# Audio tower, 16 clips on one core: the turns of each engine's threads written out in a table, with a possible change of turn at every wait

## The chip, the cores and the metric

One Trainium2 chip, one core of it. The time is device microseconds of one launch. Three runs of the kernel before took 862.12, 856.47 and 860.31 us; their median is 860.31 us.

## The reference

The input is x, 16 clips of 256 rows of 192 numbers. Five blocks follow each other; all weights are inputs.

```
h = L0_tok(x)                                   # attention of 12 heads, queries max-pooled 2:1 -> 128 rows a clip
h = h + L0_attn(layernorm(h))                   # linear attention with 64 random features, then its own layer norm
h = h + L0_ffn(layernorm(h))                    # 3 experts of 192-768-192 (gelu); each clip uses its best one
h = h + L1_attn(layernorm(h))                   # selective scan over the 128 rows
h = h + L1_ffn(layernorm(h))                    # 192-128-192-192 (relu) and a layer norm

# L0_ffn:  scores = softmax(mean(x, rows) @ Wg.T); one expert (the largest score) times its score
# L1_attn: delta = softplus(x @ W_delta.T + bias)
#          h_t = exp(delta*A) * h_{t-1} + (exp(delta*A) - 1)/(delta*A) * delta * B_t * x_t ;  y_t = sum_n h_t * C_t
#          with 192 channels of 16 states, B_t and C_t each x @ (192 -> 3072)
```

## The kernel before, in words

The clips are worked off in four groups (`G = 4`) of four clips (`GB = 4`). What a group goes through is cut into three **threads**:

- **attention** (A below): the projections of queries, keys and values, scores, softmax (`t_p`), weighted values (`t_o`, `t_ot`), the output projection and `h`.
- **middle** (M): layer norm (`ln_*`), transposes into `x_h`/`x_l`/`x_d`/`x_e` (split operands: a product that needs more digits than fp16 is summed from five fp16 products, L855 to L859), the linear attention (random features L1079, L1106, L1115 and DVE L1493 to L1513, projection and its evacuation L1528, its layer norm, `h` at L1541), then the gate (`m_*`, the chosen expert `m_idx` L1574), the experts (up L855 to L859 with expert weights `w_h`, gelu on ACT L741 and L742, down L1162, `h` at DVE L1584), and last the delta of the scan (products, z at DVE L1595, exp and ln on ACT L758 to L763, `s_dt` at L1601).
- **scan** (S): `NT = 24` tiles of 128x512. A tile is two products on PE (B and C, each L855 to L859 with `sw_*` weights and 512 columns), exp of delta*A on ACT (L773, L782), the weighing on POOL (L550), then on DVE the scan's input (L1613), the scan itself (L1622) and the product with C (L1629), and the sum over states. In groups 0 and 1 that sum is a POOL addition (L543) and the B and C products each have one PSUM bank; in groups 2 and 3 it is done by PE, the scan's input lies in PSUM and each product has two banks. After the tiles comes the scan's tail (`kn_*`, the last feed-forward, L1647 to L1685, the store).

Time is cut into six **stages**. In stage s the kernel works on attention of group s, middle of group s-1 and scan of group s-2, so stages 0 and 5 hold one thread alone, stages 2 and 3 hold three, and stage 4 holds middle and scan. In stages 0 and 1 a fourth thread, **setup** (W), splits the weights that arrive by DMA into fp16 parts, on ACT (L591, L593) and DVE (L1344, L1347).

There is no scheduler at run time: each engine executes one fixed list of instructions, and waits at semaphores. Each engine's block has its own generators `attention(g)`, `middle(g)`, `scan(g)` and `setup(s)`, which emit instructions and `yield` between pieces. `program` (L284) interleaves them. Every thread has a list of assumed durations of its pieces (`T_TIMES`, `M_TIMES`, `S_TIMES`) and a span of the stage (`T_SPAN` and so on); a piece's due time is its share of the stage, and the pieces of all threads are emitted by due time. The lists are the same for all engines, so piece k of a thread stands at about the same share of the stage on PE, DVE, ACT and POOL. A piece may hold several waits: the three evacuations of the features (L1493) are one piece on DVE, each with its own wait for PE, and so are the whole projection of a layer and all 16 weighted values of a clip.

The changed functions touch nearly every line of the program, since a `yield` is added at every wait; what they compute and what they wait for stays. The one that decides the order is this one:

```
for s in range(G + 2):
    ...
    order = sorted((a + (z - a) * sum(times[:k]) / sum(times), t, k)
                   for t, (_, times, (a, z)) in enumerate(threads) for k in range(len(times)))
    for _, t, _ in order:
        next(threads[t][0])
```

The steps of the scan on DVE (L1613 is the first's instruction, L1629 the second's), with the waits that the prediction speaks of:

```
def tile_bx(g, i):
    wait(e, s_bps, g, i + 1)                      # PE: the B product of tile i
    wait(e, s_wxs, g, i + 1)                      # POOL: the weighing of tile i (L550)
    ...
def tile_product(g, k):
    wait(e, s_hs, g, k + 1)                       # the scan of tile k (L1622)
    wait(e, s_cps, g, k + 1)                      # PE: the C product of tile k
    ...
```

## Time and profile before

| | |
|---|---|
| runs | 862.12, 856.47, 860.31 us (median 860.31) |
| profiled execution | 858.25 us, its span 856.5 us |
| mean granted clock of TensorE | 0.900 |
| PE busy | 694.8 us (81%), 4642 instructions |
| DVE busy | 611.2 us (71%), 1158 instructions |
| ACT busy | 391.6 us (46%) |
| POOL busy | 323.4 us (38%) |
| DMA | 19.6 MB, mean 23 GB/s |

PE is TensorE's matmuls and PEld its weight loads, which run beside them; DVE is VectorE, ACT ScalarE, POOL GpSimd. The span is from the first to the last instruction of the profiled execution. Busy time is summed over instructions; matmuls are pipelined and their ends are modelled. A granted clock of 1 is the full one. The releaser of a wait is inferred from the semaphore events, and is the last of several.

### The profile page before, as it was taken

Reading aid. Unit: us, or ns where it says so; the run is one execution under the profiler, and the core shown is the slowest. Engines: PE = TensorE matmul, PEld = TensorE weight load, DVE = VectorE, ACT = ScalarE, POOL = GpSimd, SP = SyncE. Lnnn points to the kernel's source line nnn. Section 1 sums busy time; section 2 is a strip of 40 time slices with the busy share of each in tenths; the row PEclk is TensorE's granted clock in tenths of the full one; section 3 lists DMA queues with packets and bytes.
Section 4 is the critical chain, followed back from the end, with each engine's and each line's share of the span. In section 5 each row is a group of like instructions: output and inputs, shape, how many; then the busy total and the mean of one; then the engine's idle time right before and its main releaser. Section 6 shows DMA issues by size and latency. Waiting matters only on the chain.

```text
span 856.5 us, 13019 instructions
## 1 busy us (share of the span) xinstructions
PE 694.8 (81%) x4642; PEld 472.1 (55%) x4642; DVE 611.2 (71%) x1158; ACT 391.6 (46%) x664; POOL 323.4 (38%) x388
## 2 busy tenths in 40 slices
PE   3866599787689996799689996789599978949984
PEld 1655458676345773477245763467256745824542
DVE  3477565865687778966787778976784698449994
ACT  3266464354747432436646432436645234274531
POOL 5022122131256855532366845431314232125431
PEclk9978599679899996999799986999899898988996
DMA  6023320200000000000000000000000000000000
GB/s 193 33 103 109 124 73 15 74 14 1 1 13 1 13 1 13 1 13 2 19 13 1 14 2 0 1 2 1 20 1 1 1 1 1 2 19 1 1 1 18
DMA packets 8943, 19.60 MB, mean 23 GB/s; under 512 B 2057, under 2 KB 4777, under 8 KB 8113
## 3 DMA queue, kind: packets, MB, share of 16 engines
q1 hardware_dynamic: 7152, 15.63, 5.2%
q10 hardware_dynamic: 1728, 3.15, 1.3%
q8 instruction: 39, 0.64, 0.3%
q14 instruction: 24, 0.19, 0.1%
HBM read 17.20 MB, written 1.57 MB: 22 GB/s over the span
## 4 chain that ended last, share of the span: by engine, by line
PE 46%; DVE 31%; issue 9%; ACT 7%; POOL 5%; DMA 1%; DVEq 0%; SPq 0%; POOLq 0%; ACTq 0%
DVE scan_arena L1622 6%; PE ps L855 5%; PE ps L859 4%; PE ps L858 4%; PE ps L856 4%; PE ps L857 4%; PE ps L1162 4%; PE ps L1115 3%; PE ps L1091 3%; PE ps L1079 2%; DVE scan_arena L1613 2%; DVE t_mx L1429 2%; PE ps L930 2%; DVE ps L1613 2%; POOL scan_arena L550 2%
## 5 line engine op out<-in xcount | busy, mean ns | idle before, releaser
L550 POOL TENSOR_TENSOR scan_arena<-scan_arena,s_x 128x512 f32<-128x512 f32 x96 | 123.4, 1286 | 163.9 <-ACT scan_arena L782 163.9
L855 PE MATMUL ps<-x_h,sw_h 128*128 128x512 f16 x192 | 79.2, 412 | 65.5 <-DVE scan_arena L1629 26.1
L773 ACT ACTIVATE scan_arena<-s_dt,a_all 128x512 f32<-128x512 f32 x96 | 68.5, 717 | 82.4 <-DVE scan_arena L1622 82.3
L1622 DVE TENSOR_TENSOR_SCAN scan_arena<-scan_arena 128x512 f32<-128x512 f32 x48 | 79.7, 1659 | 1.6
L543 POOL TENSOR_TENSOR scan_arena<-scan_arena 128x512 f32<-128x512 f32 x44 | 73.4, 1667 | 16.3 <-DVE scan_arena L1629 16.2
L856 PE MATMUL ps<-x_l,sw_h 128*128 128x512 f16 x192 | 78.5, 409 | 0.0
L857 PE MATMUL ps<-x_h,sw_l 128*128 128x512 f16 x192 | 78.3, 408 | 0.0
L858 PE MATMUL ps<-x_d,sw_d 128*128 128x512 f16 x192 | 77.7, 405 | 0.0
L859 PE MATMUL ps<-x_e,sw_d 128*128 128x512 f16 x192 | 77.6, 404 | 0.0
L855 PEld LDWEIGHTS ps<-x_h,sw_h 128*128 128x128 f16 x192 | 20.7, 108 | 93.8 <-DVE scan_arena L1613 34.4
L1629 DVE SCALAR_TENSOR_TENSOR scan_arena<-ps,scan_arena 128x512 f32<-128x512 f32 x96 | 65.9, 687 | 4.7 <-PE ps L859 2.5
L463 POOL TENSOR_TENSOR ln_rs<-ln_ve,minus_half 128x4 f32<-128x4 f32 x16 | 16.6, 1040 | 127.2 <-DVE ln_ve L1379 127.2
L782 ACT ACTIVATE scan_arena<-scan_arena 128x512 f32<-128x512 f32 x96 | 59.6, 625 | 1.4
L1622 DVE TENSOR_TENSOR_SCAN scan_arena<-scan_arena,ps 128x512 f32<-128x512 f32 x48 | 58.6, 1220 | 1.6
L639 ACT ACTIVATE t_p<-t_p 128x512 f32<-128x512 f32 x48 | 30.1, 627 | 59.2 <-DVE t_p L1433 59.0
L453 POOL TENSOR_TENSOR t_qm<-t_qa,halfmask 128x512 f32<-128x512 f32 x16 | 16.6, 1039 | 82.3 <-DVE t_qa L1398 82.3
L1429 DVE TENSOR_REDUCE t_mx<-ps 128x4 f32<-128x512 f32 x48 | 32.7, 680 | 19.7 <-PE ps L930 19.1
L1613 DVE SCALAR_TENSOR_TENSOR ps<-ps,ra_all,scan_arena 128x512 f32<-128x512 f32 x48 | 36.0, 750 | 11.6 <-PE ps L859 6.6
L1414 DVE TENSOR_TENSOR t_p<-ps,t_p 128x512 f16<-128x512 f32 x48 | 32.5, 681 | 15.7 <-ACT t_p L649 15.6
L569 POOL TENSOR_TENSOR kn_rs<-kn_ve,minus_half 128x4 f32<-128x4 f32 x8 | 8.5, 1062 | 82.8 <-DVE kn_ve L1369 82.8
L1613 DVE SCALAR_TENSOR_TENSOR scan_arena<-ps,ra_all,scan_arena 128x512 f32<-128x512 f32 x48 | 35.5, 739 | 5.5 <-POOL scan_arena L550 5.5
L953 PE MATMUL ps<-ident,t_p 128*128 128x128 f32 x192 | 33.1, 301 | 5.8 <-DVE t_p L1433 3.3
(299 smaller groups left out, 1868.2 us busy)
## 6 DMA issues: line engine op xcount, KB each, us to landing
scan_arena<-in_w_scan_dram SPq DMA_DIRECT2D x5, 1280.0 KB
x_raw<-in_x_t_dram ACTq DMA_DIRECT2D x12, 256.0 KB, 2.6
scan_arena<-in_w_exp_dram SPq DMA_DIRECT2D x3, 768.0 KB
w<-in_w_dram SPq DMA_DIRECT2D x1, 1728.0 KB
out_dram<-scan_arena SPq DMA_DIRECT2D x8, 192.0 KB, 2.0
scan_arena<-in_w_att_dram SPq DMA_DIRECT2D x1, 1152.0 KB
...
```

The costliest lines, as they stand in the source:

```text
L543: tt(s_acc[:, half, :], s_acc[:, half, :], s_h[:, k % NH, :], ALU.add).then_inc(s_sum.sem, 1)
L550: tt(s_w[:, i % NW, :], s_w[:, i % NW, :], s_x[:, i // N1, :], ALU.mult).then_inc(s_wxs.sem, 1)
L773: act(s_a[:, i % NA_, :], s_dt[:, i // N1, :], ACT.Exp, scale=a_all[:, i:i + 1]).then_inc(s_as.sem, 1)
L782: act(s_w[:, i % NW, :], s_a[:, i % NA_, :], ACT.Copy, bias=-1.0).then_inc(s_ws.sem, 1)
L855: mm(o, a[0], b[0], start=True, stop=False)
L856: mm(o, a[0], b[1], start=False, stop=False)
L857: mm(o, a[1], b[0], start=False, stop=False)
L858: mm(o, a[2], b[2], start=False, stop=False)
L859: return mm(o, a[3], b[3], start=False, stop=True)
L1613: stt(out=scan_in(g, i), in0=o, scalar=ra_all[:, i:i + 1], in1=w, op0=ALU.mult, op1=ALU.mult).then_inc(s_bx.sem, 1)
L1622: e.tensor_tensor_scan(s_h[:, i % NH, :], s_a[:, i % NA_, :], scan_in(g, i), 0.0, ALU.mult, ALU.add).then_inc(s_hs.sem, 1)
L1629: stt(out=st, in0=bank(scan_bank(g, k, 1)), scalar=1.0 / WS, in1=st, op0=ALU.mult, op1=ALU.mult).then_inc(s_pr.sem, 1)
```

## The change

`program` gets the name of its engine and a table. `ORDER[engine][stage]` is a string of turns: `A2 M2 A` is two pieces of attention, two of middle, one of attention. The lists of assumed durations and the spans are gone, each engine has an order of its own, and a `yield` stands ahead of every wait (or group of waits that guards one instruction), so that the thread can change there. The order within a thread, the stages, all instructions of PE, DVE and POOL, their operands, tiles and semaphores stay. On ACT the number of table loads in the list falls from 23 to 21, since those depend on what stands next to each other. In setup a chunk's two activations on ACT are one piece now.

```diff
-        T_TIMES = [3, 2, 2] + GB * [3, 3, 3, 3, 3, 3, 3] + [2, 2]
-        M_TIMES = ([3.9, 5.2, 6.5, 4, 5, 3.5, 2, 2, 2, 2, 4, 4, 4, 4, 5]
-                   + [5, 4, 3.9, 2.6, 3.9, 3.9, 3.9, 6, 3, 6, 5, 5, 5, 5, 4.8, 3.6, 7.2, 3.6, 7.2])
-        SETUP_SPAN, LATE_SPAN = (0.04, 0.94), (0.1, 1)
-        T_SPAN, M_SPAN, S_SPAN = (0, 0.97), (0, 1), (0, 0.99)
-        S_TIMES = 2 * NT * [1.3] + [3, 4, 2, 3, 4, 4, 3, 2, 3]
...
+        ORDER = {
+            'POOL': [
+                'A20',
+                'M2 A4 M A2 M A4 M3 A6 M2',
+                'M2 S3 A S A S3 A S16 A S A M A M S2 A S2 A S5 A2 S4 M3 S A S A S5 A S4 A3 S2 M2 S',
...
+        def program(engine, attention, middle, scan, setup=None):
+
+            for s, turns in enumerate(ORDER[engine]):
+                running = {}
                 if s < G:
-                    threads.append((attention(s), T_TIMES, T_SPAN))
+                    running['A'] = attention(s)
...
-                order = sorted((a + (z - a) * sum(times[:k]) / sum(times), t, k) for t, (_, times, (a, z)) in enumerate(threads)
-                               for k in range(len(times)))
-                for _, t, _ in order:
-                    next(threads[t][0])
+                for thread in running.values():
+                    next(thread, None)
+                for turn in turns.split():
+                    for _ in range(int(turn[1:] or 1)):
+                        next(running[turn[0]], None)
```

A piece before and after, on POOL (the same is done in every generator of every engine):

```diff
             def queries(g, b):
 
+                yield
                 if b:
                     wait(e, t_s, g, b)
                 wait(e, t_qmax, g, 2 * b + 1)
...
+                yield
                 wait(e, t_qmax, g, 2 * b + 2)
```

Three places of the lists. First the end of stage 1 on **ACT**. L591 and L593 are setup, L741 and L742 are the gelus of two experts' up products, L639 is attention's exp. Before:

```order
L591 ACTIVATE sw_h<-scan_arena 128x1280
L741 ACTIVATE arena<-ps 128x512
L742 ACTIVATE arena<-ps 128x256
L639 ACT_TABLE_LOAD
L639 ACTIVATE t_p<-t_p 128x512
L741 ACT_TABLE_LOAD
L741 ACTIVATE arena<-ps 128x512
L742 ACTIVATE arena<-ps 128x256
L593 ACTIVATE sw_d<-scan_arena 128x1280
L639 ACT_TABLE_LOAD
L639 ACTIVATE t_p<-t_p 128x512 x2
```

After, with the lines of the changed kernel (L619 was L593, L751 and L752 were L741 and L742, L668 was L639, L680 keeps a transposed tile and L652 evacuates values, both of attention):

```order
L619 ACTIVATE sw_d<-scan_arena 128x1280
L680 ACTIVATE t_p<-ps 128x512
L751 ACTIVATE arena<-ps 128x512
L752 ACTIVATE arena<-ps 128x256
L652 ACTIVATE t_vh<-ps 128x12x32
L751 ACTIVATE arena<-ps 128x512
L752 ACTIVATE arena<-ps 128x256
L675 DMA x_raw<-in_x_t_dram 128x512
L751 ACTIVATE arena<-ps 128x512
L752 ACTIVATE arena<-ps 128x256
L668 ACT_TABLE_LOAD
L668 ACTIVATE t_p<-t_p 128x512 x3
```

The gelus stand in a row now and attention's three exps behind all of them, so the pair of table loads around the single exp is gone; both of setup's activations have moved ahead of them.

Second, the start of stage 4 on **DVE**, where middle's layer norm has just been handed to POOL and ACT. Before (L1374 and L1386, L1393 are middle's):

```order
L1613 SCALAR_TENSOR_TENSOR ps<-ps,ra_all,scan_arena 128x512
L1622 SCALAR_TENSOR_TENSOR scan_arena<-scan_arena,ps 128x512
L1629 SCALAR_TENSOR_TENSOR scan_arena<-ps,scan_arena 128x512
L1374 COPY xn<-xn 128x4x64
L1613 SCALAR_TENSOR_TENSOR ps<-ps,ra_all,scan_arena 128x512
L1622 SCALAR_TENSOR_TENSOR scan_arena<-scan_arena,ps 128x512
L1629 SCALAR_TENSOR_TENSOR scan_arena<-ps,scan_arena 128x512
L1613 SCALAR_TENSOR_TENSOR ps<-ps,ra_all,scan_arena 128x512
L1622 SCALAR_TENSOR_TENSOR scan_arena<-scan_arena,ps 128x512
L1386 TENSOR_TENSOR x_l<-ps,x_h 128x512
L1393 TENSOR_TENSOR x_e<-ps,x_d 128x512
```

After (L1649, L1659, L1667 are the scan's three steps; L1405 was L1374, L1419 and L1427 were L1386 and L1393):

```order
L1649 SCALAR_TENSOR_TENSOR ps<-ps,ra_all,scan_arena 128x512
L1659 SCALAR_TENSOR_TENSOR scan_arena<-scan_arena,ps 128x512
L1405 COPY xn<-xn 128x4x64
L1419 TENSOR_TENSOR x_l<-ps,x_h 128x512
L1427 TENSOR_TENSOR x_e<-ps,x_d 128x512
L1667 SCALAR_TENSOR_TENSOR scan_arena<-ps,scan_arena 128x512
L1649 SCALAR_TENSOR_TENSOR ps<-ps,ra_all,scan_arena 128x512
L1659 SCALAR_TENSOR_TENSOR scan_arena<-scan_arena,ps 128x512
```

The operand split stands behind one scan instead of three, and the product with C of the first tile behind it instead of ahead of it.

Third, **DVE** in stage 2 around the evacuation of the linear attention's projection (L1528). Before:

```order
L1386 TENSOR_TENSOR x_l<-ps,x_h 128x512
L1393 TENSOR_TENSOR x_e<-ps,x_d 128x512
L1613 SCALAR_TENSOR_TENSOR scan_arena<-ps,ra_all,scan_arena 128x512
L1622 SCALAR_TENSOR_TENSOR scan_arena<-scan_arena 128x512
L1398 TENSOR_TENSOR t_qa<-t_qa 128x2x64
L1400 TENSOR_TENSOR t_qr<-t_qr 64x2x64
L1414 TENSOR_TENSOR t_p<-ps,t_p 128x512
L1629 SCALAR_TENSOR_TENSOR scan_arena<-ps,scan_arena 128x512
L1528 SCALAR_TENSOR_TENSOR arena<-ps,arena 128x384 x2
```

After, from the same `x_l` on (L1433, L1436 were L1398, L1400; L1453 was L1414, L1447 was L1409; L1560 was L1528):

```order
L1419 TENSOR_TENSOR x_l<-ps,x_h 128x512
L1433 TENSOR_TENSOR t_qa<-t_qa 128x2x64
L1436 TENSOR_TENSOR t_qr<-t_qr 64x2x64
L1667 SCALAR_TENSOR_TENSOR scan_arena<-ps,scan_arena 128x512
L1649 SCALAR_TENSOR_TENSOR scan_arena<-ps,ra_all,scan_arena 128x512
L1659 SCALAR_TENSOR_TENSOR scan_arena<-scan_arena 128x512
L1427 TENSOR_TENSOR x_e<-ps,x_d 128x512
L1453 TENSOR_TENSOR t_p<-ps,t_p 128x512 x2
L1447 SCALAR_TENSOR_TENSOR t_vl<-ps,t_vh 128x12x32
L1667 SCALAR_TENSOR_TENSOR scan_arena<-ps,scan_arena 128x512
L1649 SCALAR_TENSOR_TENSOR scan_arena<-ps,ra_all,scan_arena 128x512
L1659 SCALAR_TENSOR_TENSOR scan_arena<-scan_arena 128x512
```

The first of the two evacuations (now single pieces) comes right behind the last row shown; one scan stood between `x_l` and it, now two do, and the stage has done 18 scans by then instead of 15.

## Rows read from the trace of the kernel before

**Rows 1.** The page: span, busy time of each engine.

```profile
span 856.5 us, 13019 instructions
PE 694.8 (81%) x4642; PEld 472.1 (55%) x4642; DVE 611.2 (71%) x1158; ACT 391.6 (46%) x664; POOL 323.4 (38%) x388
```

**Rows 2.** Windows, one for each stage: length, busy us of each engine, clock, DMA.

```profile
0.00:108.00 108.00, 67.65 (x483) 52.38 (x485) 62.73 (x116) 48.46 (x79) 27.28 (x50) 0.83 0.33 112
108.00:222.00 114.00, 96.25 (x794) 78.65 (x793) 71.71 (x159) 57.52 (x96) 24.58 (x25) 0.86 0.10 33
222.00:414.00 192.00, 159.57 (x1117) 104.86 (x1116) 148.09 (x276) 91.28 (x162) 98.05 (x104) 0.94 0.02 6
414.00:608.00 194.00, 164.54 (x1117) 107.07 (x1116) 149.82 (x279) 90.29 (x160) 94.57 (x98) 0.92 0.02 6
608.00:765.00 157.00, 136.35 (x801) 89.77 (x799) 103.64 (x212) 67.76 (x116) 43.53 (x60) 0.92 0.01 3
765.00:857.00 92.00, 70.44 (x340) 39.32 (x340) 75.21 (x117) 36.34 (x56) 35.40 (x51) 0.85 0.03 9
```

**Rows 3.** The same view, stretches within stage 2 (three) and stage 4 (two).

```profile
232.00:318.00 86.00, 81.66 (x528) 52.86 (x527) 67.02 (x96) 42.49 (x77) 54.94 (x54) 0.96 0.03 7
318.00:374.00 56.00, 40.17 (x271) 22.93 (x269) 52.36 (x95) 19.76 (x36) 31.02 (x36) 0.88 0.02 6
374.00:414.00 40.00, 33.32 (x298) 26.82 (x298) 24.11 (x73) 19.11 (x34) 8.29 (x9) 0.98 0.03 8
...
618.00:698.00 80.00, 79.69 (x441) 52.26 (x442) 54.46 (x88) 33.05 (x54) 23.95 (x34) 0.92 0.00 1
698.00:710.00 12.00, 6.35 (x25) 2.91 (x24) 11.79 (x24) 3.42 (x5) 4.08 (x7) 0.86 0.00 1
```

**Rows 4.** Timeline of ACT at the end of stage 1: start, us, engine, line.

```profile
197.85 1.28 ACT L639 ACT_TABLE_LOAD   x1
...
199.79 1.28 ACT L741 ACT_TABLE_LOAD   x1
202.08 0.60 ACT L741 ACTIVATE arena<-ps 128x512 f32<-128x512 f32 x1 [1.00 <-PE ps L859]
```

**Rows 5.** Waits at the start of stage 2 (222 to 233 us).

```profile
PE ps L855 <- DVE scan_arena L1613: 5.0, 1, 5.0
DVE scan_arena L1613 <- POOL scan_arena L550: 2.9, 1, 2.9
```

**Rows 6.** Waits at the start of stage 4 (612 to 620 us).

```profile
PE ps L855 <- DVE scan_arena L1622: 5.5, 1, 5.5
```

**Rows 7.** Waits in the second half of stage 4 (698 to 765 us).

```profile
DVE h L1584 <- PE ps L1164: 9.5, 4, 3.2
...
PE ps L1233 <- DVE h L1639: 4.0, 1, 4.0
...
ACT arena L758 <- DVE arena L1595: 3.8, 1, 3.8
```

**Rows 8.** The page's groups of the scan on DVE: busy us, mean ns.

```profile
L1622 DVE TENSOR_TENSOR_SCAN scan_arena<-scan_arena 128x512 f32<-128x512 f32 x48 | 79.7, 1659 | 1.6
L1629 DVE SCALAR_TENSOR_TENSOR scan_arena<-ps,scan_arena 128x512 f32<-128x512 f32 x96 | 65.9, 687 | 4.7 <-PE ps L859 2.5
L1622 DVE TENSOR_TENSOR_SCAN scan_arena<-scan_arena,ps 128x512 f32<-128x512 f32 x48 | 58.6, 1220 | 1.6
L1613 DVE SCALAR_TENSOR_TENSOR ps<-ps,ra_all,scan_arena 128x512 f32<-128x512 f32 x48 | 36.0, 750 | 11.6 <-PE ps L859 6.6
```

**Rows 9.** Timeline of DVE and POOL around one scan of stage 2.

```profile
366.58 3.39 DVE L1622 TENSOR_TENSOR_SCAN scan_arena<-scan_arena 128x512 f32<-128x512 f32 x1
...
366.36 1.26 POOL L550 TENSOR_TENSOR scan_arena<-scan_arena,s_x 128x512 f32<-128x512 f32 x1
367.63 1.26 POOL L543 TENSOR_TENSOR scan_arena<-scan_arena 128x512 f32<-128x512 f32 x1
```

**Rows 10.** Timeline of DVE: the projection's evacuation in stage 2.

```profile
319.52 1.00 DVE L1528 SCALAR_TENSOR_TENSOR arena<-ps,arena 128x384 f32<-128x384 f32 x2
```

504 lines of the change are left out of this document (253 added, 251 removed), and 37 rows, old and new, of the table ORDER.

## The prediction

> **What bounds the kernel now.** I read the page's engine shares first. PE is busy 694.8 of the 856.5 us of the span, DVE 611.2 [rows 1]: no single engine fills the time, so the question is where PE idles and who it waits for. The windows by stage come next [rows 2]. PE idles 40 us in stage 0, 18 in stage 1 (114 less 96.25), 32 in stage 2, 29 in stage 3, 21 in stage 4 and 22 in stage 5, 162 in all. Stages 0 and 5 hold one thread, and there is nothing to interleave; the change can work on the 100 us of stages 1 to 4 (17.8, 32.4, 29.5, 20.7).
>
> The third view cuts a stage with three threads [rows 3]. The reader is to see three stretches with three limits. From 232 to 318 us PE is busy 81.66 of 86: PE sets the time, DVE has 19 us to spare. From 318 to 374 DVE is busy 52.36 of 56 and PE idles 15.8: DVE sets it. From 374 to 414 nobody is full on DVE (24.11 of 40), and PE works with short waits: this is the middle's own chain, experts and gate, to the delta of the next scan. Stage 3 has the same three. In stage 4 PE is full from 618 to 698 (79.69 of 80), and from 698 to 710 DVE is (11.79 of 12) while PE idles 5.65. Besides these there is a hole at each start of a scan: PE waits 5.0 us for the first scan steps in stage 2, where DVE itself waits 2.9 for POOL [rows 5], and 5.5 us in stage 4 [rows 6].
>
> **The change part by part.** It adds no instruction on PE, DVE and POOL, so their busy times should stay within 1% of those before. All it can do is fill or open idle time, and each term is a piece of the idle time above.
>
> *Stages 0 and 5.* Stage 5 has the same list before and after: 0. In stage 0 only setup's pieces move between attention's; ACT takes one chunk's two activations in one go. I take 0 and keep ±2.
>
> *Stage 1.* Its end is the middle's chain through gelu and down products, with attention's exp between. The first fence of ACT shows the single exp gone from between the gelus, and with it two table loads of 1.28 us each [rows 4]. These 2.6 us were not wholly on the path: the gelu behind the second load waited another 1.00 us for PE's up product [rows 4], which in its turn stood behind attention's products, and these move behind it too. So of 2.6 us between 0 and all is gained, and with setup's work out of the way on DVE and ACT it can be up to 5. I take 2, near the loads' own cost: −2 (0 to −5).
> By the Trainium skill (ScalarE: Activation LUTs, What ACT_TABLE_LOAD costs) a switch of tables costs a load of about 1283 ns and a drain of about 1380 ns, together 2.66 us. The trace has the 1.28 of the load, and no drain of 1.38 behind it: the gelu's start is explained by PE's product. With the page's figure the pair would be worth 5.3 instead of 2.6, an estimate, and the end of my bounds.
>
> *Stages 2 and 3.* Counted by what DVE has done of the scan when it comes to a milestone of the middle, the new list is nearly the old one. In stage 2 the middle's attention is normalised behind 11 scans instead of 9, the projection's evacuation behind 18 instead of 15 (17 in stage 3; third pair of fences), `h` behind 18 instead of 17, and the first `h` of the experts behind 24 as before. So the big stretches keep their order. Three pieces differ. First, the start: PE's transposes of the middle stand behind two scan products instead of six, so PE has 1 us of work in the hole of 5.0 [rows 5]: −1 in each stage. Second, two or three scan steps move from the stretch that DVE bounds to the one that PE bounds, where DVE has 19 us free. A step is 0.75 + 1.66 + 0.69 = 3.1 us of DVE [rows 8], so 6 to 9 us of DVE's work leave a stretch in which PE idles 15.8 [rows 3]; but its products, on PE, go to the stretch in which PE is full. The one cancels most of the other. I take −2 in each, between 0 and −8. Third, the end: z and the output step of attention no longer stand behind the tail's moments: −1 (0 to −2). Together −4 in each of the stages, −8.
>
> *Stage 4.* Here the middle is put ahead of the scan: the operand split behind one scan instead of three (second pair of fences), the normalisation behind 9 instead of 12, the projection's evacuation behind 12 instead of 15; then seven scan steps in a row, and at `h` the counts meet again (19 against 17). The gain at the start is some of the 5.5 us [rows 6]: 1.5. In the middle, seven scan steps ahead of `h` give PE products to do while the middle's norm runs, where it idled 5.65 [rows 3], and the first sum's wait of 4.0 us for the scan's `h` [rows 7] is part of that: 2. At the end z now comes right behind the operand split instead of behind the tail's moments; ACT waited 3.8 us for z [rows 7], and PE's product must be there too: 1.5. The waits of the experts' `h` for the down products, 9.5 us in four [rows 7], stay, since they are the chain itself. Together −5 (0 to −9).
>
> *DVE beside POOL.* A scan with both inputs in SBUF took 1659 ns in the mean, one with an input in PSUM 1220 [rows 8]. The longest look is 3.39 us, with two POOL instructions of 1.26 us beside it [rows 9]. The order on POOL decides how often that happens, and it changes: a run of sixteen scan pieces stands in stage 2's list now. If none met, the 48 scans would be 0.44 us shorter, 21 us of DVE; if each met a whole POOL instruction, they would be 0.82 us longer, 39 us. Only DVE's stretches pass that on, 56 of the 192 us of a stage (0.29): −6 to +11. Nothing in the lists favours one side: 0.
>
> Sum: 0 − 2 − 4 − 4 − 5 + 0 = −15 on the profiled execution's 858.25 us, so **843 us**. That execution lies 2 us under the median of 860.31, within the runs' own spread of 5.7, so I make no correction. With its bounds each term gives 836 to 850 as this case's own range.
>
> **The rivals.**
> *A. The idle time closes on a larger scale* (828 us). A change of turn at each wait lets PE go on wherever a piece of three or six waits held it: the features, the projections, the weighted values. The forecast closes 15 of the 100 us of stages 1 to 4; twice the share is 30 us: 828. For it: DVE has 19 us and PE 16 in complementary stretches [rows 3]. Against: the counts at the milestones hardly move in stages 2 and 3.
>
> *B. Nothing to tell* (856 us). PE is full for 86 us and 80 us, DVE for 56 [rows 3], and the last 40 us of a stage are one chain; then only 2 of stage 1 are left. For it: just those counts. A difference within 1% (8.6 us) is about what a measurement of this kernel can't tell from none.
>
> *C. The projection comes late: slower* (873 us). In stages 2 and 3 the projection's products on PE now stand behind three more scan products and ten of attention's, and the last five behind two more, five products or 2.5 steps. Where DVE gates these products (each frees its bank only when L1629 has read it) they cost 2.5 × 3.1 = 7.7 us, in each of two stages, and the middle is the chain that ends the stage. In stage 4 `h` stands behind five more steps than the evacuation did, of 0.75 + 1.22 + 0.69 = 2.66 us, 13.3, less the three steps that the evacuation came sooner, 8.0: 5.3 late. 7.7 × 2 + 5.3 = 20.7, less 5.5 for the starts, the end and stage 1 gives +15: 873. It decides once the evacuation L1528 ends more than 4 us later after a stage's start than before (97.5 us in stage 2, 319.52 less 222 [rows 10]), without `h` of the experts catching up.
>
> *D. The scans on DVE meet POOL more often* (855 us). By the rows, a scan of SBUF operands grows when POOL works beside it [rows 9]. At its upper bound this costs 11 us on top of the forecast's 843: 854 to 855. For it: the long runs on POOL put L550 and L543 next to each other. Against: they did so in the trace of before too.
> The Trainium skill (SBUF — State Buffer, SBUF: two separate sides) says of such a pair that the port is an exclusive lock and not a shared bandwidth, so that the loser stands still for the other's whole instruction. 3.39 us for a scan beside two of 1.26 agrees; by a split of bandwidth a scan would grow less and the mean would hardly depend on the order.
>
> *E. The change doesn't do what it says.* The lists show that the orders do differ on all four engines at the places quoted; I give this nothing.
>
> **How the numbers follow.** Forecast 0.42, A 0.20, B 0.20, C 0.13, D 0.05. 1% is 8.6 us around 860.3: 851.7 to 868.9. Forecast and A lie below, 0.62; B and D within, 0.25; C above, 0.13. The range takes in forecast, B and D whole, and A down to 824; what is left out is C's 0.13 above 868 and some 0.06 of A below: 824 to 868.
>
> **What would show it.** Right: two table loads fewer on ACT and gelus in a row in stage 1; PE's first waits of stages 2 and 4 shorter by 1 to 2 us; stages 2 and 3 at 187 to 191 us each and stage 4 near 152; busy times as before. Wrong towards A: PE idles less than 10 us in the stretch that DVE bounds. Wrong towards C: stages 2 and 3 longer than 194 with PE or DVE busy on the scan while L1528 waits. D: the mean of L1622 with SBUF inputs above 2.0 us instead of 1.66. If most of the change fell in stages 0 or 5, I would have missed where it works.

## The result and the profile after

The changed kernel takes 808.15 us (median of 4 runs, 806.77 to 811.13), the kernel before 858.39 us beside it; the ratio is 0.9422, 95% interval 0.9364 to 0.9479. That is 50 us less. The prediction said 843 us with a range of 824 to 868: the sign was right, the size was not, and the time lies below the range.

The page of the changed kernel, as in [rows 1]:

```profile
span 807.1 us, 13017 instructions
PE 676.5 (84%) x4642; PEld 464.6 (58%) x4642; DVE 595.6 (74%) x1158; ACT 390.8 (48%) x662; POOL 319.0 (40%) x388
```

The reader should compare the busy times first. They were to stay within 1%. With the same 4642 products PE is busy 18.3 us less, and DVE 15.6 us less with the same 1158 instructions. So of the 49.4 us of span, 31.1 are idle time of PE that went, and 18.3 are PE's own work done faster, at a mean granted clock of 0.919 instead of 0.900.

From here on a stage ends with the end of `s_dt` on DVE (L1601 before, L1637 after), and stage 0 with the first `ln_nu` of the middle's norm; the cuts differ a little from those of [rows 2]. Windows of the kernel before:

```profile
0.00:98.80 98.80, 60.73 (x445) 47.15 (x446) 59.40 (x110) 41.53 (x66) 23.98 (x46) 0.86 0.35 122
98.80:226.10 127.30, 106.73 (x851) 85.88 (x849) 76.67 (x170) 68.48 (x115) 27.89 (x29) 0.84 0.09 30
226.10:416.80 190.70, 158.81 (x1107) 104.52 (x1106) 147.73 (x277) 89.86 (x159) 98.05 (x104) 0.93 0.02 6
416.80:610.70 193.90, 164.44 (x1113) 106.40 (x1112) 149.84 (x281) 90.35 (x159) 94.57 (x98) 0.92 0.02 6
610.70:766.40 155.70, 133.65 (x794) 88.79 (x792) 103.62 (x214) 66.47 (x114) 43.53 (x60) 0.93 0.01 3
766.40:856.50 90.10, 70.44 (x340) 39.32 (x340) 73.94 (x116) 34.95 (x55) 35.40 (x51) 0.86 0.03 9
```

And of the changed kernel:

```profile
0.00:93.80 93.80, 58.12 (x445) 44.00 (x446) 59.90 (x109) 41.90 (x66) 25.74 (x46) 0.87 0.38 128
93.80:216.80 123.00, 104.06 (x842) 83.75 (x841) 74.19 (x170) 65.44 (x111) 24.11 (x29) 0.86 0.09 31
216.80:399.60 182.80, 157.58 (x1104) 105.77 (x1103) 142.55 (x279) 89.96 (x160) 94.16 (x104) 0.93 0.03 9
399.60:572.50 172.90, 154.37 (x1112) 105.28 (x1111) 144.53 (x280) 90.59 (x160) 96.09 (x98) 0.95 0.02 6
572.50:717.20 144.70, 132.08 (x805) 86.44 (x803) 100.56 (x210) 68.03 (x114) 43.48 (x60) 0.97 0.00 1
717.20:807.10 89.90, 70.27 (x340) 39.32 (x340) 73.88 (x115) 34.88 (x55) 35.37 (x51) 0.88 0.03 9
```

The stages lost 5.0, 4.3, 7.9, 21.0, 11.0 and 0.2 us; the forecast had 0, 2, 4, 4, 5 and 0. PE's idle time (length less busy) went from 38.1, 20.6, 31.9, 29.5, 22.1 and 19.7 us to 35.7, 18.9, 25.2, 18.5, 12.6 and 19.6.

Where stage 3 got shorter is seen in its four stretches: from its start to the middle's normalisation (L1513 before), from there to the end of `h`, to the first expert's `h`, and to `s_dt`. Before, then after:

```profile
416.80:496.00 79.20, 71.75 (x449) 44.30 (x447) 61.48 (x93) 42.88 (x75) 55.28 (x57) 0.96 0.04 13
496.00:528.60 32.60, 25.46 (x166) 15.55 (x165) 27.40 (x53) 9.90 (x18) 16.58 (x18) 0.79 0.00 1
528.60:570.90 42.30, 33.62 (x216) 21.46 (x217) 36.09 (x62) 16.55 (x31) 17.55 (x19) 0.92 0.00 1
570.90:610.70 39.80, 33.62 (x288) 25.09 (x287) 24.87 (x75) 21.03 (x35) 5.16 (x5) 0.96 0.01 1
```

```profile
399.60:476.40 76.80, 72.91 (x452) 45.77 (x451) 63.23 (x89) 42.68 (x75) 55.56 (x59) 0.95 0.03 8
476.40:504.10 27.70, 24.02 (x192) 16.65 (x192) 24.02 (x53) 10.51 (x19) 12.57 (x12) 0.94 0.00 1
504.10:540.00 35.90, 30.10 (x219) 19.71 (x217) 31.40 (x65) 16.54 (x31) 21.52 (x21) 0.95 0.01 1
540.00:572.50 32.50, 27.34 (x257) 23.15 (x254) 25.89 (x78) 20.86 (x35) 6.43 (x6) 0.98 0.04 13
```

All four gained: 2.4, 4.9, 6.4 and 7.3 us. The second and third rows are the stretch that DVE bounded. PE idled 15.8 us in it and now idles 9.5; in the second row alone it was 7.1 us at a granted clock of 0.79, and is 3.7 us at 0.94. What went is PE's waits for the scan's steps on DVE, which free the banks of its products (waits of PE, 496 to 570.9 us before, 476.4 to 540 us after; L1667 was L1629):

```profile
PE ps L855 <- DVE scan_arena L1629: 12.2, 7, 2.8
```

```profile
PE ps L869 <- DVE scan_arena L1667: 2.5, 2, 1.9
```

In the last stretch, the experts', the wait of their `h` for the down products went (565 to 612 us before, 535 to 573 us after; L1622 was L1584). The gelus' waits for PE's up products fell there from 14.5 to 7.6 us:

```profile
DVE h L1584 <- PE ps L1164: 10.2, 4, 4.7
```

```profile
DVE h L1622 <- PE ps L1182: 0.2, 1, 0.2
```

Stage 2 is another picture. There the start gained 5.7 us, and the stretch that DVE bounds got longer, from 72.5 to 78.1 us, with 15.7 us of PE idle in it as before (16.0); the first expert's `h` comes as late as it did, and all of the stage's gain, 7.9 us, lies behind it. The wait at the start of stage 2 [rows 5] is nearly gone (waits of the changed kernel, 214 to 224 us):

```profile
DVE scan_arena L1649 <- POOL scan_arena L575: 2.9, 1, 2.9
...
PE ps L869 <- DVE scan_arena L1649: 0.3, 1, 0.3
```

DVE still waits 2.9 us for POOL, but PE has the middle's transposes to do meanwhile: 0.3 us instead of 5.0.

### The profile page after: what moved, and what is told of

Read it like the earlier page. It is cut to its first block, busy times and chain, and to the rows that moved or that the text cites. A ratio compares the mean times of both kernels' runs of the same rounds, so it can differ in the third digit from the quotient of the medians.

```text
span 807.1 us, 13017 instructions
## 1 busy us (share of the span) xinstructions
PE 676.5 (84%) x4642; PEld 464.6 (58%) x4642; DVE 595.6 (74%) x1158; ACT 390.8 (48%) x662; POOL 319.0 (40%) x388
## 4 chain that ended last, share of the span: by engine, by line
PE 55%; DVE 23%; issue 10%; ACT 7%; POOL 4%; DMA 1%; DVEq 0%; SPq 0%; POOLq 0%; ACTq 0%
PE ps L869 5%; DVE scan_arena L1659 5%; PE ps L873 5%; PE ps L872 5%; PE ps L870 5%; PE ps L871 5%; PE ps L1180 4%; PE ps L1132 3%; PE ps L1107 3%; PE ps L1123 2%; PE ps L1094 2%; POOL scan_arena L575 2%; DVE ps L1649 2%; PE ps L975 2%; DVE t_mx L1470 2%
## 5 line engine op out<-in xcount | busy, mean ns | idle before, releaser
L575 POOL TENSOR_TENSOR scan_arena<-scan_arena,s_x 128x512 f32<-128x512 f32 x96 | 133.1, 1386 | 137.9 <-ACT scan_arena L792 137.9
L869 PE MATMUL ps<-x_h,sw_h 128*128 128x512 f16 x192 | 77.4, 403 | 21.3 <-DVE scan_arena L1659 8.6
L1659 DVE TENSOR_TENSOR_SCAN scan_arena<-scan_arena 128x512 f32<-128x512 f32 x48 | 80.4, 1675 | 1.0
L871 PE MATMUL ps<-x_h,sw_l 128*128 128x512 f16 x192 | 76.5, 398 | 0.0
L1667 DVE SCALAR_TENSOR_TENSOR scan_arena<-ps,scan_arena 128x512 f32<-128x512 f32 x96 | 65.8, 685 | 8.8 <-PE ps L873 7.0
L567 POOL TENSOR_TENSOR scan_arena<-scan_arena 128x512 f32<-128x512 f32 x44 | 59.6, 1355 | 29.2 <-DVE scan_arena L1667 28.8
L1659 DVE TENSOR_TENSOR_SCAN scan_arena<-scan_arena,ps 128x512 f32<-128x512 f32 x48 | 58.6, 1220 | 1.6
L668 ACT ACTIVATE t_p<-t_p 128x512 f32<-128x512 f32 x48 | 29.6, 626 | 47.1 <-DVE t_p L1475 46.8
L1649 DVE SCALAR_TENSOR_TENSOR scan_arena<-ps,ra_all,scan_arena 128x512 f32<-128x512 f32 x48 | 35.7, 744 | 20.8 <-POOL scan_arena L575 10.8
L1649 DVE SCALAR_TENSOR_TENSOR ps<-ps,ra_all,scan_arena 128x512 f32<-128x512 f32 x48 | 36.0, 751 | 14.9 <-PE ps L873 9.2
L502 POOL TENSOR_TENSOR t_qm<-t_qa,halfmask 128x512 f32<-128x512 f32 x16 | 16.6, 1039 | 71.5 <-DVE t_qa L1433 71.5
L869 PEld LDWEIGHTS ps<-x_h,sw_h 128*128 128x128 f16 x192 | 20.4, 106 | 39.2 <-DVE scan_arena L1667 11.4
L1453 DVE TENSOR_TENSOR t_p<-ps,t_p 128x512 f16<-128x512 f32 x48 | 32.0, 683 | 13.8 <-ACT t_p L680 13.5
L710 ACT ACTIVATE xn<-h,ln_nm,ln_rs 128x192 f32<-128x192 f32 x48 | 22.3, 538 | 31.8 <-POOL ln_nm L520 31.8
```

What stands on the lines that cost most here:

```text
L567: tt(s_acc[:, half, :], s_acc[:, half, :], s_h[:, k % NH, :], ALU.add).then_inc(s_sum.sem, 1)
L575: tt(s_w[:, i % NW, :], s_w[:, i % NW, :], s_x[:, i // N1, :], ALU.mult).then_inc(s_wxs.sem, 1)
L869: mm(o, a[0], b[0], start=True, stop=False)
L871: mm(o, a[1], b[0], start=False, stop=False)
L1649: stt(out=scan_in(g, i), in0=o, scalar=ra_all[:, i:i + 1], in1=w, op0=ALU.mult, op1=ALU.mult).then_inc(s_bx.sem, 1)
L1659: e.tensor_tensor_scan(s_h[:, i % NH, :], s_a[:, i % NA_, :], scan_in(g, i), 0.0, ALU.mult, ALU.add).then_inc(s_hs.sem, 1)
```

## The experiments

All kernels but e8, e11 and e12 have the changed kernel's fine pieces with the order of before written as turns, and one part of the order changed. OLD and NEW stand for the two tables, and some diffs give the edit in words. A ratio is to the kernel before, run beside it on the same chip.

| | what is new in it | ratio, 95% interval | us gained |
|---|---|---|---|
| e1 | nothing: old order, fine pieces | 0.9983 (0.9951 to 1.0015) | 1.5 |
| e4 | stage 0 | 0.9922 (0.9895 to 0.9949) | 6.7 |
| e15 | stage 0, ACT only | 0.9949 (0.9925 to 0.9973) | 4.4 |
| e16 | stage 0, DVE only | 1.0013 (0.9995 to 1.0032) | -1.1 |
| e7 | stage 1 | 0.9954 (0.9926 to 0.9983) | 3.9 |
| e17 | stages 2 and 3 | 0.9603 (0.9554 to 0.9653) | 34.0 |
| e3 | their head | 0.9801 (0.9737 to 0.9865) | 17.0 |
| e2 | their end | 0.9850 (0.9797 to 0.9902) | 12.8 |
| e13 | their end, PE and DVE only | 0.9925 (0.9896 to 0.9954) | 6.4 |
| e6 | stage 4 | 0.9935 (0.9916 to 0.9953) | 5.6 |
| e5 | one move on PE | 0.9997 (0.9965 to 1.0029) | 0.3 |
| e14 | that move, and one on DVE | 1.0013 (0.9988 to 1.0038) | -1.1 |
| e9 | `h` sooner on DVE | 0.9966 (0.9941 to 0.9990) | 2.9 |
| e10 | z sooner on DVE | 0.9939 (0.9919 to 0.9960) | 5.2 |
| e18 | POOL only | 1.0083 (1.0059 to 1.0107) | -7.1 |
| e8 | changed kernel, stage 3's list for stage 2 | 0.9410 (0.9386 to 0.9433) | 50.6 |
| e11 | the same up to the first down product | 0.9430 (0.9397 to 0.9463) | 48.7 |
| e12 | changed kernel again, beside e11 | 0.9458 (0.9425 to 0.9491) | 46.4 |

The gain is one less the ratio, times the 855 to 858 us of before.

**e1: the finer pieces alone.**

```diff
-        ORDER = NEW
+        ORDER = OLD
```

> The finer pieces and the turns' table with the order of before in it: every yield of the change, none of its moves. Theory (the order is all of it): within 0.5% of before, 856 to 862 us. Rival (cutting the pieces itself does something, by the places at which the lists end): at least 5 of the 50 us, 853 or less.

0.9983: the yields by themselves are worth nothing that can be told. So the gain comes from the order.

**e4, e15, e16: stage 0.** The expected 0 was wrong here, so it was taken apart.

```diff
             'ACT': [
-                'A3 W A8 W A2 W A5 W A4 W A3 W A7 W A2 W A5',
+                'A4 W A9 W2 A3 W A6 W2 A2 W A9 W A6',
...
             'DVE': [
-                'A9 W A4 W A10 W A5 W A4 W A5 W A5 W A5 W A4 W A4 W A5 W A4 W A2 W A4',
+                'A13 W A8 W A4 W A6 W3 A W A15 W A W2 A13 W2 A3 W A6',
```

> The new order in stage 0 alone, where it only moves the setup pieces of ACT and DVE. In the traces stage 0 ended 5.0 us sooner. Theory (those pieces stood in attention's way): 4 to 5 us less than before, 853 to 855. Rival (the DMAs of the weights or the clock differed between the two traces): within 1 us of before.

> The order of before, and in stage 0 the new place of setup's pieces on ACT alone. e4 with ACT and DVE gave 6.7 us (2.4 of it in the stage itself by the traces, the rest with a mean clock of 0.910 against 0.903). Theory (DVE's pieces are the longer ones and wait for ACT's, so both have to move): 1 to 3 us, 854 to 856. Rival (ACT's pieces alone stood in the way): 5 us or more.

> The counterpart: setup's new place on DVE alone in stage 0. Theory (as e15): 1 to 3 us less, since DVE now stands behind ACT's parts less often; it can be slower where DVE waits for a part that ACT makes later. Rival (DVE's pieces alone stood in the way): 5 us or more.

The two halves together (e4) gave 6.7 us, ACT's alone 4.4, DVE's alone nothing or a loss; both expectations for the halves were off. In the traces stage 0 ended after 97.0 us in e4 and e15, 99.4 in e1 and 100.5 in e16. The waits of 40 to 100 us show what stood in the way, first in e1, then in e4:

```profile
PE ps L991 <- DVE t_vl L1447: 6.6, 3, 2.9
DVE t_p L1453 <- ACT t_p L680: 4.1, 6, 1.4
```

```profile
PE ps L991 <- DVE t_vl L1447: 4.2, 3, 1.4
...
DVE t_p L1453 <- ACT t_p L680: 1.9, 4, 0.9
```

Attention's loop in stage 0 goes over ACT (kept transposes, L680) to DVE (L1453, L1447) to PE (L991). Setup's pieces, on ACT two activations of 0.83 us each for the smaller weights, sat in it. PE was idle there before, and "idle" had been read as "nothing to interleave". The traces show 2.4 us of the 6.7. The mean clock of e4's runs was 0.910 beside 0.903 of before, by the slope at the end of this document another 2.4 us, an estimate; the rest stays open. e16's runs had only 0.894, by the same slope 3 us: DVE's half alone is not shown to cost time, nor to save any.

**e7: stage 1.**

```diff
             'ACT': [
...
-                ('A2 M A W A M2 A2 M3 A M3 A3 M4 A2 M4 A2 M2 W M A M A5 M2 A4 W A2 M A M2 A3 M A2 M A2 M A W M A M A4 '
-                 'M A M10'),
+                'A2 M A M A2 M W A2 W A3 M12 A M3 A3 M A M W A M A4 M2 A5 M3 A6 M A M W A M A M A M A5 M A M10',
```

(and the same stage on PE, DVE and POOL)

> The new order in stage 1 alone, with its two table loads fewer on ACT. From the traces 4.4 us less (127.3 to 122.9). Theory: 3 to 5 us less than before, 852 to 854; if the loads and not the rest of the order made it, the stretch from the first expert's h to s_dt carries it (34.9 to 32.5), and that from the start to h (5.5 us less in the trace of after) nothing. Rival: no difference.

3.9 us, as expected, with stage 1 at 123.2 instead of 126.7 us. The stretch that holds the two loads, from the first expert's `h` to `s_dt`, has about half of it: 34.9 us before and 32.5 in the changed kernel. That the loads alone made this half was not tried. Ahead of it the way from the features to the evacuation of the k-v products fell from 14.7 to 12.0 us and that from the projection's evacuation to `h` from 6.3 to 4.2, while the way to the features and that from `h` to the first expert each grew by some 2 us.

**e3, e2 and e17: stages 2 and 3, head, end and whole.** The cut is the first expert's down product; before it one order, behind it the other's order of what is left.

```diff
             'DVE': [
...
-                 'M2 S A2 S3 M S2 A5 M S9 A2 M S A3 S2 M A M9 A M S3 A M2 A2 S9 M2 A2 M3 S5'),
+                 'M2 S A2 S3 A4 M S11 M A2 S A3 M S A M2 S A2 M8 A S6 M2 S M S4 M S M S3 A2 S2 A M3 A'),
```

(e2, the last line of stage 2's turns; stage 3 and PE and ACT likewise, POOL's end is the same in both)

> The counterpart: in stages 2 and 3 the new list up to the first expert's down product, then the order of before for what remains; stages 0, 1, 4 and 5 as before. By the segments of the traces the head gained 0.2 us in stage 2 and 13.7 in stage 3. Theory (head and tail are independent): 14 us less than before, 842 to 848, nearly all in stage 3. Rival (stage 3's gain is from a better clock or from its neighbours and not from its own order): 3 us or less.

> The order of before everywhere, except in stages 2 and 3 from the first expert's down product on (PE, DVE, ACT, POOL), where the rest of each thread follows the new list. From the traces, the stretch from the first expert's h to s_dt shrank from 39.6 to 31.9 us in stage 2 and from 39.8 to 32.4 in stage 3. Theory (the gain of this stretch is made in it): 15 us less than before, 841 to 847. Rival (it was prepared by the scans and the attention being further on at its start): less than 4 us gained, 854 or more.

> The new order in the whole of stages 2 and 3, the order of before elsewhere. Theory (head and end add up): 12.8 + 17.0 = 30 us less than before, 826 to 830, stages 2 and 3 at 183 and 173 us in the trace. Rival (they share a part): 20 to 25 us, 832 to 837.

17.0 and 12.8 us, and 34.0 together: both parts have a gain of their own, and they add up at least. In size e2 held, while e3 and e17 gained more than was expected (842 to 848 and 826 to 830 us; they took 838.34 and 823.63). "Nearly all in stage 3" did not hold for e3: against e1's trace, stage 2 is 5.6 us shorter and stage 3 9.4. Another 3.1 us lie in stage 5, whose list is the same, with a clock of 0.90 instead of 0.86.

With stages 0, 1 and 4 the product of the ratios is 0.9603 x 0.9922 x 0.9954 x 0.9935 = 0.9423, beside 0.9422 for the whole change. So the stages' own orders account for the whole within the intervals (some 0.006 for the product); that it agrees to the last digit is luck, since e1's 0.9983 is in all four factors and without the three repeats of it the product is 0.947. The traces do show that a stage leans on the one before. Stage 4 with its old list took 153.1 us behind the old stage 3 (e1) and 151.2 behind the new one (e17); with its new list 151.3 behind the old one (e6) and 144.7 behind the new one.

**e5 and e14: the end's cause, first try.** In before, the last but one up product of the experts stands on PE behind two pieces of attention, one of which waits for DVE. e5 moves it ahead of them.

```diff
             'PE': [
...
-                 'M2 S A2 S M S A2 S M6 S A2 S M5 S A S2 A4 S3 A2 S2 A S2 A2 S M5 S A2 S2 M A2 S M2 S A S M2 S A6 M2 A '
-                 'M2 A2 S2 M A S2 A S4 M6 A4 M5 A2'),
+                 'M2 S A2 S M S A2 S M6 S A2 S M5 S A S2 A4 S3 A2 S2 A S2 A2 S M5 S A2 S2 M A2 S M2 S A S M2 S A5 M3 '
+                 'A2 M A2 S2 M A S2 A S4 M6 A4 M5 A2'),
```

> The order of before (in fine pieces) with one move on PE in stages 2 and 3: the up products of the last clip's expert stand ahead of two pieces of attention (the transposes of t_o, which wait for DVE, and one chunk of scores) instead of behind them. Theory (the experts' stretch was held up by attention's pieces that wait for DVE in the middle of it): 3 us less in each stage, 848 to 852. Rival (the stretch is the chain of gelu and down products, whatever stands between): within 1 us of 856.

No gain, the theory fell. DVE's timeline in e5 shows why:

```profile
390.11 0.42 DVE L1441 COPY t_ot<-ps 96x256 f32<-96x256 f32 x1 [5.51 <-PE ps L927]
390.45 0.40 DVE L1622 SCALAR_TENSOR_TENSOR h<-ps,m_w,h 128x192 f32<-128x192 f32 x1
```

Attention's `t_ot` now gets its input later, and the middle's `h` (L1622 here) stands behind it on DVE; the wait moved from one engine to the other. e14 turns those two round as well:

```diff
             'DVE': [
...
-                 'M2 S A2 S3 M S2 A5 M S9 A2 M S A3 S2 M A M9 A M S3 A M2 A2 S9 M2 A2 M3 S5'),
+                 'M2 S A2 S3 M S2 A4 M A S9 A2 M S A3 S2 M A M9 A M S3 A M2 A2 S9 M2 A2 M3 S5'),
```

> e5 with one piece moved on DVE too: attention's t_ot stands behind the second expert's h instead of ahead of it. In e5 that h waited 5.51 us behind t_ot, and the third down product, which needs the bank that h frees, behind it. Theory (a move on PE alone shifts the wait to DVE, both together remove it): the experts' stretch from 20.1 to 16 or 17 us, 6 to 8 us less than before, 848 to 850. Rival (the third of the four, whose gelu stands behind an exp and two table loads, is next in line): 18.5 us or more, 853 or more.

Again no gain, the experts' stretch at 20.7 and 20.4 us, as the rival had it. ACT in e14:

```profile
382.34 1.28 ACT L668 ACT_TABLE_LOAD   x1
383.64 0.63 ACT L668 ACTIVATE t_p<-t_p 128x512 f32<-128x512 f32 x1
384.28 1.28 ACT L751 ACT_TABLE_LOAD   x1
386.11 0.60 ACT L751 ACTIVATE arena<-ps 128x512 f32<-128x512 f32 x1 [0.55 <-PE ps L873]
```

The next gelu came behind two table loads and an exp, but then still waited 0.55 us for PE's up product. So the loads were not the last thing in its way either.

**e13: the end without ACT.**

```diff
             'PE': NEW from the first down product on
             'DVE': NEW from the first down product on
-            'ACT': NEW from the gelus on
+            'ACT': OLD
```

> As e2 (the new order from the first expert's down product on in stages 2 and 3), but on PE and DVE only; ACT and POOL keep the order of before. e2 gave 12.8 us. Theory (PE's and DVE's order make the end, as a pair): 10 to 13 us less than before, 843 to 847. Rival (ACT's exps and gelus and their table loads have a part): 8 us or less, and the experts' stretch (20.1 before, 13.4 and 17.2 in e2) in between.

Half of e2's gain, 6.4 us. With ACT's list of before, table loads and all, the experts' stretch (first to last `h`) is as short as in e2, 13.4 and 17.3 us instead of 20.1 in e1: PE and DVE make that part, and ACT's loads between the gelus are not what held it up. In stage 3 the whole end is as in e2; in stage 2 the way from the experts' last `h` to z is 17.1 us instead of 11.0. ACT, then DVE:

```profile
400.94 1.86 ACT L710 ACTIVATE xn<-h,ln_nm,ln_rs 128x192 f32<-128x192 f32 x4 [3.40 <-POOL ln_nm L520]
402.70 0.57 ACT L680 ACTIVATE t_p<-ps 128x512 f16<-128x512 f32 x1
...
403.31 0.69 DVE L1453 TENSOR_TENSOR t_p<-ps,t_p 128x512 f16<-128x512 f32 x1 [3.71 <-ACT t_p L680]
```

Attention's kept transpose (L680) stands on ACT behind the middle's norm (L710), which waits 3.40 us for POOL; DVE wants it sooner and waits 3.71. One piece out of its place on the third engine goes with 6 us lost in this stage.

**e9: `h` sooner.** The 15.0 us between the projection's evacuation and `h`, 4.2 and 4.8 in the changed kernel, were the most visible difference in the head.

```diff
             'DVE': [
...
-                 'A3 S M9 S2 A S M2 S2 A3 S M3 S2 A2 S M10 S2 A2 S M5 S3 A3 S2 M9 S A2 S2 M S A3 S2 M5 S A S3 M6 A3 S2 '
+                 'A3 S M9 S2 A S M2 S2 A3 S M13 S2 M5 A2 S3 A2 S4 A3 S2 M9 S A2 S2 M S A3 S2 M5 S A S3 M6 A3 S2 M2 S '
```

> The order of before with one move on DVE in stages 2 and 3: the moments of the middle's norm stand right behind the projection's evacuation and h (before: L1541) right behind the next scan, instead of six scan pieces and five of attention between. From the evacuation's end to h it took 15.0 us, in the changed kernel 4.2 and 4.8. Theory 1 (the middle is the chain that ends the stage, so h sooner is the gain): 8 to 10 us less in each stage, 836 to 842. Theory 2 (DVE bounds this stretch and works off the same pieces in any order): that segment 10 us shorter, the next one longer by as much, 853 to 858. Either shows the segment at 5 to 6 us.

Near the second theory: 2.9 us. Stage 2 of e1, then of e9, to `h` and from there to the first expert's `h`:

```profile
226.10:336.30 110.20, 92.89 (x606) 57.92 (x604) 87.19 (x142) 52.40 (x92) 71.05 (x74) 0.93 0.03 8
336.30:377.30 41.00, 34.13 (x217) 22.15 (x218) 35.57 (x62) 16.55 (x31) 19.92 (x22) 0.88 0.02 7
```

```profile
225.40:327.70 102.30, 88.31 (x555) 55.54 (x552) 79.47 (x132) 50.87 (x90) 65.70 (x68) 0.93 0.02 6
327.70:374.10 46.40, 36.55 (x268) 22.80 (x269) 41.95 (x72) 18.03 (x34) 25.27 (x28) 0.92 0.05 12
```

`h` came 7.9 us sooner and the first expert only 2.5: DVE had 10 instructions more to do in the next stretch, 41.95 us of its 46.4.

**e10: z sooner.**

```diff
             'DVE': [
...
-                 'M2 S A2 S3 M S2 A5 M S9 A2 M S A3 S2 M A M9 A M S3 A M2 A2 S9 M2 A2 M3 S5'),
+                 'M2 S A2 S3 M S2 A5 M S9 A2 M S A3 S2 M A M9 A M S3 A M2 A2 M2 S9 A2 M3 S5'),
```

> The order of before with one move on DVE in stages 2, 3 and 4: the two z pieces ahead of the scan's tail moments. This is the end of stage as the prediction had it, 1 us in stages 2 and 3 and 1.5 in stage 4. From the experts' last h to z it took 12.4 us in stage 3, in the changed kernel 9.2; in stage 4 10.5 and 8.5 to 8.9. Theory (z waited for those moments alone): 2 to 3 us less per stage, 848 to 851. Rival (PE's product or ACT is next in line): 1 us or less per stage, 854 to 857.

5.2 us in three stages. The way from the experts' last `h` to z fell from 12.4 to 9.4 us in stages 2 and 3, the one behind it grew from 6.6 to 8.1, so 1.5 to 1.6 each; in stage 4 from 10.5 to 8.5 with nothing given back, 2.0.

**e6: stage 4.**

```diff
             'DVE': [
...
-                 'S2 M2 S4 M S2 M S9 M S3 M11 S3 M2 S9 M5 S5'
+                 'M S M S11 M S M S M10 S M S2 M4 S10 M3 S5'
```

(the end of stage 4's turns on DVE; the whole stage on all engines is new)

> The new order in stage 4 alone. From the traces stage 4 shrank from 155.7 to 144.7 us, 153.1 in the kernel with fine pieces and the old order. Theory (additive by stage): 9 to 11 us less than before, 846 to 848. Rival (it profits from an earlier stage's state or clock): 5 us or less.

5.6 us where 9 to 11 were expected, nearer to the rival's 5: the stage took 151.3 us here and 144.7 in the changed kernel, with the same list. Of these 6.6 us, 3.9 are idle time of PE and 2.7 its own work. Both begin at the seam of the two stages: with the old end of stage 3 in front, PE's first transposes of stage 4 wait for the middle's normalised rows (PE's waits, 608.3 to 665 us in e6, then 572.5 to 626 us in the changed kernel):

```profile
PE ps L1001 <- ACT xn L710: 6.7, 1, 6.7
```

```profile
PE ps L1001 <- ACT xn L710: 1.0, 1, 1.0
```

Right behind that wait PE had half of its clock for 5 us, where the changed kernel has the full one behind its 1.0 us. Windows of e6, then of the changed kernel:

```profile
613.30:618.60 5.30, 5.30 (x15) 2.38 (x16) 2.86 (x4) 1.73 (x4) 0.49 (x2) 0.50 0.00 0
```

```profile
574.50:580.00 5.50, 4.48 (x24) 2.16 (x22) 2.81 (x7) 2.67 (x6) 2.46 (x4) 1.00 0.01 3
```

The changed kernel has its own wait just ahead, 4.1 us for attention's `t_ot`, and behind that a clock of 0.51 for 3.4 us. So a long wait of PE costs more than its own length.

**e18: POOL alone.**

```diff
-            'POOL': OLD
+            'POOL': NEW in stages 1, 3 and 4
```

> The order of before on PE, DVE and ACT; POOL has the new order in stages 1, 3 and 4 (0 is the same). Theory (POOL's order matters only for what it meets on DVE, and alone it moves little, since it follows DVE's waits): within 2 us of before, the mean of the scan with SBUF inputs within 30 ns of 1658 and that of POOL's sum within 100 ns of 1668. Rival D turned round (POOL's order is what avoids the collisions): POOL's sums at 1500 ns or less and 3 us gained or more.

7.1 us slower, which neither expected; the clock, 0.898 beside 0.905, is worth 2.6 of it by the slope below, an estimate. POOL's sums took 1631 ns in the mean, and the scan with SBUF inputs 1683. Stage 1 took 131.2 us and stage 3 197.2 (126.7 and 191.9 in e1). In stage 1 POOL stood 18.0 us before a product of PE (L1094; 1.5 in e1), and in stage 3 its weighings waited 53.3 us for ACT instead of 33.0: by these waits the new POOL order asks for results that the old orders of PE and ACT make later.

**e8, e11 and e12: a better list for stage 2.** Stages 2 and 3 do the same work but for the loads of clips, yet took 182.8 and 172.9 us. e8 uses stage 3's turns for stage 2, e11 only to the first down product.

```diff
             'PE': [
...
-                stage 2's turns
+                stage 3's turns
```

> The changed kernel with stage 3's turns also used for stage 2 (the loads of the next group's clips, which stage 3 has not, stand ahead of the attention piece that follows them). Stage 2 took 182.8 us with its own list, stage 3 172.8 with its list, for the same work but the loads; in stage 2 the projection's evacuation comes 34.0 us after the normalisation, in stage 3 22.9. Theory (the list of stage 2 is the weaker one, by that place): stage 2 at 173 to 176 us and 799 to 802 in all. Rival (stage 3 is shorter since its scan or its clock is better off): 806 to 811.

> The changed kernel with stage 3's turns for stage 2 up to the first expert's down product, and stage 2's own from there on. In e8 stage 2 took 107.8 us to h and 35.9 from h to the first expert's h, in the changed kernel 111.0 and 39.9; the rest took 33.6 with stage 3's list and 31.9 with its own. Theory (the pieces add up): stage 2 at 175.6 us, 7 us less than in the changed kernel, 801 to 803. Rival (e8's gain in stage 2 is no gain in the whole, as e8's own time says): 805 to 809.

> The changed kernel itself, its table only broken into lines in another way, run beside e11 on the same chip, so that these two can be compared. Expected: 806 to 811, stages as in its first trace within 2 us, the mean clock at 0.92 against 0.90 of before.

Stage 2 took 177.4 us in e8 and 175.8 in e11 (182.6 in e12), so its own list is the weaker one. But the whole took 806.76, 807.77 and, for e12, 808.16 us, with overlapping intervals: both rivals held, and no version is shown to beat the changed kernel. In e11's trace stages 0 and 1 took 221.2 us instead of 216.2, with the very same lists. Windows of stage 0, first e12, then e11:

```profile
30.00:60.00 30.00, 21.41 (x192) 17.93 (x191) 24.89 (x41) 18.32 (x31) 6.92 (x7) 0.89 0.23 84
60.00:92.80 32.80, 19.61 (x209) 15.28 (x205) 26.22 (x52) 16.34 (x26) 5.84 (x8) 0.84 0.45 164
```

```profile
30.00:60.00 30.00, 19.93 (x189) 16.12 (x186) 24.83 (x41) 18.20 (x31) 7.05 (x7) 1.00 0.22 83
60.00:96.50 36.50, 25.86 (x214) 20.73 (x211) 25.90 (x51) 16.71 (x26) 5.89 (x8) 0.64 0.40 148
```

Full clock in the first stretch and 0.64 in the next, where e12 has 0.89 and 0.84. That eats most of the 6.8 us of stage 2; why the clock falls at another time was not found.

**Not tried.** The new order on one engine of stages 1 to 4 and the old on the others (but for POOL), and the new order with the old coarse pieces on PE or DVE. By the lists the engines would wait for each other in a circle there; no run shows it.

## Why the prediction was wrong

The step that failed is the term of stages 2 and 3. From "the new list is nearly the old one", a count of scans at milestones, it concluded that the stretch that DVE bounds and the experts' chain would stay; the runs give 34.0 us there instead of 8. Two steps more failed: stage 0 at nothing, and DVE beside POOL at nothing.

- **Stages 0 and 5: 0.** Stage 5 held (90.1 and 89.9 us). Stage 0 did not: 6.7 us (e4), mostly by ACT's list (e15). "There is nothing to interleave" was wrong: setup's pieces were interleaved, and in the loop that made PE idle.
- **Stage 1: -2.** Measured 3.9 (e7), in the bounds; half of it outside the stretch with the loads.
- **Stages 2 and 3: -8.** Measured 34.0 (e17). The counts at the evacuation, at `h` and at the experts' first `h` come out of the traces. The 9 and 11 scans said of the normalisation belong to the evacuation of the k-v products (L1502); at the normalisation of stages 2 and 3 it is 13 before and 12 or 13 after. But such counts leave out which piece stands directly ahead of a waiting one. *The start* was to give 1 us in each; PE's wait in stage 2 fell from 5.0 to 0.3 and the features came 5.0 us sooner, while in stage 3 they came as late as before (33.2 and 33.3 us). *The scan steps moved between stretches* were to give 2, "the one cancels most of the other"; the head, start included, gave 17.0 in both stages (e3), by the trace 9.4 of it in stage 3, where the same 11 scans stand in the stretch that DVE bounds as before, and PE's waits for the product step in it fell from 12.2 to 2.5 us in the changed kernel. *The end* was to give 1; it gave 12.8 in both (e2), and z, the only piece named, 1.5 each of it (e10). The larger part is the experts' stretch, 20.1 us in e1 and 13.4 and 16.6 in the changed kernel, for which the prediction had no term.
- **Stage 4: -5.** 5.6 by itself (e6): right in size. The trace of the whole has 11.0, and the difference is not in stage 4's list, which is e6's: it comes with what stands ahead of it.
- **DVE beside POOL: 0.** It looked at the mean of the scan alone, and that did stay. What changed is where the long scans fall, and other instructions of DVE (next section).
- **Busy times stay within 1%.** PE's and DVE's fell 2.6%.
- **The range.** Even with every term at its favourable bound (2, 5, 22, 9 and 6 us) the sum is 814 us: no choice within the bounds reaches 808.
- **Rival A** (828 us) had the right place and too little of it, and its reason (pieces that may end at every wait) is no cause by e1; it only permits the order. Its sign, PE idle for less than 10 us in the stretch that DVE bounds, came in stage 3 (9.5) and not in stage 2 (15.7). **Rival C** was half right: in stage 2 the evacuation ended 106.8 us after the stage's start instead of 94.4, past the point from which C was to decide, but the first expert's `h` came after 150.9 us as before (151.0). The projection was not the chain there. **Rival D** did not come: the mean of the scan went from 1659 to 1675 ns, not above 2.0 us.

## DVE beside POOL

Over the whole run the scan with both inputs in SBUF takes what it took: 1659 ns in the mean before [rows 8], 1675 after. But its place changed. In stage 3 the 13 scans of the stretch that PE bounds took 20.5 us before and 25.1 after, and the 11 of the stretch that DVE bounds fell. Windows of the scan alone in that stretch (length, busy us of these instructions), before, after, and in e18, where only POOL's list is new:

```profile
496.00:570.90 74.90, 19.17 (x11) 0.86 0.00 1
```

```profile
476.40:540.00 63.60, 15.97 (x11) 0.95 0.00 1
```

```profile
503.90:577.00 73.10, 15.47 (x11) 0.86 0.00 1
```

In e18 too the 13 scans of the stretch ahead took 25.4 us, so it is POOL's order that decides which scans are long. e18 also shows that 3.7 us less of scans don't shorten the stretch by themselves (72.5 us in e1): PE still waited 6.5 us there for the product step. In e3, with the new head on all engines, the 11 scans took 16.0 us and the stretch 62.9. In stage 2 the 11 scans of before took 19.4 us and the 12 of the changed kernel 20.0, and there this stretch did not gain.

Other groups fell as well. POOL's sum (L567, L543 before) and the middle's `h` (L1574, L1541 before), changed kernel first:

```profile
L567 POOL TENSOR_TENSOR scan_arena<-scan_arena 128x512 f32<-128x512 f32 x44 | 59.6, 1355 | 29.2 <-DVE scan_arena L1667 28.8
L1574 DVE SCALAR_TENSOR_TENSOR h<-arena,ln_rs,h 128x192 f32<-128x192 f32 x16 | 5.8, 411 | 0.0
```

```profile
L1541 DVE SCALAR_TENSOR_TENSOR h<-arena,ln_rs,h 128x192 f32<-128x192 f32 x16 | 10.4, 711 | 0.0
```

POOL's sum fell from 1667 to 1355 ns, while its weighing (L575, L550 before) rose from 1286 to 1386. `h` fell from 711 to 411 ns, four in a row on the middle's chain: 1.2 us a stage. With the maximum over pairs of queries (`t_qa`, 469 to 282 ns, and `t_qr`, 551 to 450) and the norm's copy (`xn` L1374, 460 to 309) that is 11.0 of the 15.6 us by which DVE's busy time fell. e3 has most of it (POOL's sum 1374, `h` 476), e2 nothing of it (1668 and 711). Either side can do it: the four `h` of stage 3 took 3.31 us in e1, 1.40 with POOL's list alone new (e18) and 1.37 with `h` moved on DVE alone (e9).

By the Trainium skill (SBUF — State Buffer, SBUF: two separate sides) the port pair that DVE's second SBUF input and GpSimd share is an exclusive lock, so a short DVE instruction can stand behind a whole POOL one. The 300 ns at `h`, an instruction with two SBUF inputs, agree. How much of the head's 17.0 us is DVE's shorter work and how much the order of the pieces was not separated.
